# A 32-sample fusion model in one kernel: the memory's tables made beside a scatter, a four-wide convolution and a pair stage that divides earlier

## The chip, the cores and the metric

The kernel runs on one core of one Trainium2 chip. The metric is device time in microseconds; the medians compared are medians of timed runs, and a difference of more than about 0.2% can be told from none.

## The reference

The model takes 32 images and text, 273 tokens of 64 channels a sample, all in float32. The parts that this change touches:

```python
# L0_attn: a long convolution over the tokens, per channel
h1 = irfft(rfft(x) * rfft(K))[:, :L]            # K: one kernel of 273 taps per channel
# L0_ffn: 8 experts, two per token; w1, w3 of each expert
h = silu(x @ w1) * (x @ w3);  y = h @ w2
# L1_attn: every token against every token of its sample
A = sa[:, :, None] + sb[:, None, :] + einsum('bid,bjd->bij', P * wc, P)
itr = einsum('bij,bjd->bid', softmax(A, axis=2), P)
cat = concatenate([P, itr]);  z = tanh(cat @ w1 + b1)
r = sigmoid(cat @ w2 + b2);  f = sigmoid(cat @ w3 + b3);  h = h + r * P + f * z
# L1_ffn: a product-key memory, 8 heads of 4096 rows
q = x @ Wq;  scores, idx = top_k(...);  k = sum(scores * keys_table[idx]);  v = sum(scores * values_table[idx])
```

## The kernel before

The program is a row of stages, one after another: tokens, ssm_kernel, conv, mix, route, experts, merge, pair, keys, memory. Each stage has its own SBUF and PSUM tiles and semaphores (class Mem) and ends in a barrier of all engines. Within a stage each engine's instructions stand in the order in which the code writes them, and waits are on semaphores that the code counts by hand; nothing reorders them. DMAs that `sync` issues leave in that order too.

- **conv** (`stage_conv`): the convolution as matmuls with a Toeplitz operand (`toep`: 91 partitions, 64 channels, 273 columns). Per channel three matmuls (273, 182 and 91 columns) sum into 32 partitions of one PSUM bank, one partition for each sample; ACT copies each bank out (L520) and POOL stores eight channels at a time. Beside it w13, the experts' weights, is split into a high and a low part (L515, L492) and stored, and zeros are written over `xs`, the array of expert slots (L479).
- **route** (`stage_route`): router logits, two choices per token, counts and slot numbers in one chain on DVE; `placed` says that the slot numbers are there. Then POOL issues 156 indirect DMAs (L933), which scatter 112 rows of 256 bytes each into `xs`.
- **pair** (`stage_pairs`): 32 samples in a software pipeline. For one sample: R on POOL, scores on PE (`psA`, L1402), row maxima on DVE, exp on ACT, nine transposes on PE (`psT`), copies to `AT`, and `attend` (L1447), whose weights hold the sample's tokens beside ones, so that the row sums come out in the lower 64 partitions of `psI`. DVE takes the reciprocal of these sums over 64x273 (L1541) and multiplies (L1543); two gate matmuls, two tanh, a mix and a fold give h. Its normalization has its inverse root on POOL, in groups of four samples, and its scaling on ACT (L1498, three instructions a sample), eight samples late; three transposes and a copy turn it.
- **keys** (`stage_keys`): score weights from Wq and the product keys, and the table of each head times its projection: 8 heads of 2 MB in, 64 fp32 matmul instructions a head, copies by ACT and DVE in turn, 2 MB out (L1766 on POOL). The memory stage reads its results.

## Time and profile before

| | us |
|---|---|
| median of 3 timed runs (7866.49 to 7869.22) | 7866.61 |
| profiled execution, its own time | 7867.9 |
| its span in the trace | 7866.0 |

The profile has shares of the whole span by engine: PE 87%, DVE 68%, ACT 56%, POOL 10%. In its 40 slices of 197 us the first ten hold all stages ahead of the memory stage; PE's digits there are 5622497284, and 9 from then on. A stage ends where the last of its engines and DMAs ends, and so its time is read from its own timeline, not from the shares. A row of the timeline that begins with SPq is a DMA being issued, not one running.

### The profile page before, as it was taken

What the parts mean: (1) busy time and instruction counts of PE and PEld (TensorE: products, weight loads), DVE (VectorE), ACT (ScalarE), POOL (GpSimd) and SP (SyncE); (2) the same over time, 40 slices, a digit from 0 to 9 for tenths busy, and PEclk for the clock granted to TensorE, in tenths of its full rate; (3) what the DMA queues carried; (4) which work ended last, traced back from release to release, by engine and by line L of the source; (5) the groups of instructions that cost most, each with busy time, mean ns of one, the idle gap of its engine ahead of it and who ended that gap; (6) DMA issues with size and microseconds to landing.
All of it is one profiled execution on the core that took longest, in us unless ns stands there. A gap on an engine that the chain in (4) does not pass through costs nothing.

```text
span 7866.0 us, 117808 instructions
## 1 busy us (share of the span) xinstructions
PE 6804.6 (87%) x28237; PEld 4103.2 (52%) x28237; DVE 5368.1 (68%) x18397; ACT 4397.6 (56%) x8810; POOL 790.4 (10%) x1887
## 2 busy tenths in 40 slices
PE   5622497284999999999999999999999999999998
PEld 4311254163555555555555555555555555555555
DVE  2161254572777777777777777777777777777776
ACT  2120243151666666666666666666666666666665
POOL 2024302520000000000000000000000000000000
PEclk7555798596999999999999999999999999999999
DMA  4522243337111111111111111111111121111111
GB/s 141 138 66 41 84 129 97 75 83 254 47 36 36 50 39 39 38 48 37 39 40 49 39 35 48 39 38 39 50 36 37 39 50 38 39 39 45 39 38 45
DMA packets 375287, 460.03 MB, mean 58 GB/s; under 512 B 156767, under 2 KB 349567, under 8 KB 371664
## 3 DMA queue, kind: packets, MB, share of 16 engines
q1 hardware_dynamic: 353904, 405.41, 20.3%
q0 software_dynamic: 20704, 46.94, 2.0%
q8 instruction: 258, 4.23, 0.2%
q14 instruction: 421, 3.45, 0.1%
HBM read 234.23 MB, written 72.99 MB: 39 GB/s over the span
## 4 chain that ended last, share of the span: by engine, by line
PE 63%; DVE 7%; issue 3%; ACT 2%; DMA 0%; DVEq 0%; SPq 0%; POOL 0%; ACTq 0%; POOLq 0%
PE mem_ps_kv L1997 41%; PE mem_ps_z L1986 11%; PE mem_ps_c L2058 3%; DVE mem_wt L2237 3%; ACT mem_ex L2106 2%; PE mem_ps_c L2043 1%; PE mem_ps_s L2033 1%; DVE mem_ps_s L2260 1%; PE mem_ps_s L2043 1%; PE mem_ps_a L2025 1%; PE mem_ps_c L2050 1%; PE mem_ps_s L2050 1%; PE mem_ps_a L2013 1%; PE mem_ps_a L2012 1%; PE mem_ps_a L2018 1%
## 5 line engine op out<-in xcount | busy, mean ns | idle before, releaser
L1997 PE MATMUL mem_ps_kv<-mem_wt,mem_table 128*128 128x488 f32 x9216 | 4570.3, 577 | 80.7 <-DVE mem_wt L2237 61.9
L2106 ACT ACTIVATE mem_ex<-mem_ps_z,mem_lift 128x488 f32<-128x488 f32 x4608 | 3060.5, 665 | 1336.8 <-PE mem_ps_z L1986 1256.1
L2237 DVE SCALAR_TENSOR_TENSOR mem_wt<-mem_ps_z,mem_ex 128x488 f32<-128x488 f32 x4608 | 3042.9, 662 | 1029.0 <-ACT mem_ex L2106 879.9
L1986 PE MATMUL mem_ps_z<-mem_Zc,mem_pick 128*128 128x488 f32 x4610 | 3104.1, 673 | 28.4 <-issue 16.7
L1997 PEld LDWEIGHTS mem_ps_kv<-mem_wt,mem_table 128*128 128x128 f32 x9216 | 1698.4, 189 | 1086.0 <-DVE mem_wt L2237 544.7
L1986 PEld LDWEIGHTS mem_ps_z<-mem_Zc,mem_pick 128*128 128x128 f32 x4610 | 876.9, 190 | 751.0 <-issue 751.0
L2325 POOL TENSOR_TENSOR mem_cand<-mem_lists 122x64 f32<-122x64 f32 (+4 forms) x725 | 150.1, 241 | 4277.2 <-DVEq L2180 4277.2
L2058 PEld LDWEIGHTS mem_ps_c<-mem_vv,mem_PT 91*91 91x91 f32 x3108 | 294.6, 162 | 122.6 <-issue 122.6
L2058 PE MATMUL mem_ps_c<-mem_vv,mem_PT 91*91 91x64 f32 x3108 | 290.3, 243 | 1.7 <-ACT mem_PT L2127 1.7
L2277 DVE SCALAR_TENSOR_TENSOR mem_acc<-mem_ps_c,mem_sm,mem_acc 91x64 f32<-91x64 f32 x777 | 193.0, 274 | 118.4 <-PE mem_ps_c L2058 116.3
L2122 ACT ACTIVATE mem_pr<-mem_ps_c,mem_mx 91x91 f32<-91x91 f32 (+1 forms) x518 | 187.2, 364 | 130.7 <-DVEq L2267 130.7
L1159 DVE TENSOR_TENSOR moe_hh<-moe_sg,moe_ps 128x512 f32<-128x512 f32 x210 | 144.4, 687 | 160.2 <-ACT moe_sg L1123 154.7
L2175 DVE MATCH_REPLACE8 mem_rest<-mem_lists,mem_S 122x64 f32<-122x64 f32 x1166 | 234.6, 208 | 1.2
L2043 PE MATMUL mem_ps_c<-mem_ks,mem_xc 128*91 128x92 f32 (+1 forms) x1036 | 226.5, 341 | 2.4 <-DVE mem_ks L2253 2.4
L1123 ACT ACTIVATE moe_sg<-moe_ps 128x512 f32<-128x512 f32 x210 | 125.5, 598 | 180.7 <-PE moe_ps L1058 180.7
L2336 POOL TENSOR_TENSOR mem_S<-mem_S,mem_cut 122x256 f32<-122x256 f32 x145 | 88.8, 612 | 1352.1 <-DVEq L2212 1352.1
L2173 DVE MAX8 mem_lists<-mem_S 122x8 f32<-122x64 f32 x1168 | 200.3, 213 | 23.8 <-ACT mem_S L2091 7.5
L2177 DVE MAX8 mem_lists<-mem_rest 122x8 f32<-122x64 f32 x1160 | 200.8, 214 | 23.0 <-DVE mem_mx L2265 7.8
L2012 PE MATMUL mem_ps_a<-mem_score_w,mem_xs 128*122 128x128 f32 x584 | 168.0, 329 | 51.6 <-DVE mem_xs L2291 50.9
L1048 PE MATMUL moe_psx<-moe_ident,moe_xr 128*128 128x128 f32 x168 | 25.6, 275 | 211.6 <-DMA moe_xr<-xs 211.6
L2043 PEld LDWEIGHTS mem_ps_c<-mem_ks,mem_xc 128*91 128x91 f32 x1036 | 124.5, 161 | 123.5 <-issue 123.5
L1249 PE MATMUL merge_pst<-merge_ident,merge_x 112*64 112x112 f32 x78 | 17.2, 393 | 194.2 <-DVEq L1295 194.2
(304 smaller groups left out, 7334.5 us busy)
## 6 DMA issues: line engine op xcount, KB each, us to landing
mem_Zc<-mem_Zh SPq DMA_DIRECT2D x580, 122.0 KB
mem_Zc<-mem_Zl SPq DMA_DIRECT2D x580, 122.0 KB
mem_xc<-x3T_halves SPq DMA_DIRECT2D x518, 136.5 KB
moe_w<-w SPq DMA_DIRECT2D x42, 704.0 KB, 4.0
tok_patches<-in_patches SPq DMA_DIRECT2D x32, 588.0 KB, 5.3
keys_raw<-in_tableT SPq DMA_DIRECT2D x8, 2048.0 KB
table<-keys_new POOLq DMA_DIRECT2D x8, 2048.0 KB
mem_table<-table SPq DMA_DIRECT2D x32, 512.0 KB
```

The lines of the kernel that those rows point to most:

```text
L1986: mm(ps_z[(b * NT4 + n) % RING][:, 0:BLK], pick[:, n % NT8], Zc[:, b % 2, n // NT8], start=True, stop=True).then_inc(z_done, 1)
L1997: last = mm(ps_kv[b % 2][:, 0:BLK], table[:, n], wt[:, (b * NT4 + n) % RING], start=n == 0, stop=n == NT4 - 1)
L2012: mm(at, x, score_w[:, 0], start=True, stop=False)
L2043: last = mm(score_to[c], xc[:, k % 2, half, chunk(c)], ks[:, 0:even[c]], start=half == 0, stop=half == 1)
L2058: last = mm(ps_c[0:CP, c * C:(c + 1) * C], PT_at[jc, c], vv[:, jc, :], start=jc == 0, stop=jc == c)
L2106: run(ex[:, k], ps_z[k][:, 0:BLK], ACT.Exp, bias=lift[:, 0:1]).then_inc(ex_ready, 1)
L2122: run(pr[:, c, 0:(c + 1) * CP], score_at[c], ACT.Exp, bias=mx[:, c:c + 1], accum_out=sm[:, c:c + 1]).then_inc(e_ready, 1)
L2173: step(dve_a, nc.vector.max(li[:, 0:8], sc))
L2175: step(dve_a, nc.vector.match_replace(rest[:, c, p], li[:, 0:8], sc, -3e38))
L2177: step(dve_a, nc.vector.max(li[:, 8:16], rest[:, c, p]))
L2237: stt(wt[:, k], ps_z[k][:, 0:BLK], 0.0, ex[:, k], ALU.is_ge, ALU.mult).then_inc(wt_ready, 1)
L2277: step(dve_c, stt(at, ps_c[0:CP, c * C:(c + 1) * C], sm[:, c:c + 1], at, ALU.mult, ALU.add))
```

## The change

Three stages are rewritten and one is gone.

1. `stage_keys` is dropped as a stage. Its work stands in `stage_route`, behind that stage's own work on PE, ACT and DVE. PE's table matmuls wait for `placed`. The table stores are issued by SP, not by POOL. The zeros for `xs` are written in route too, in 12 DMAs ahead of the table's loads, and POOL's scatter waits for them.
2. `stage_conv` takes four channels in a round, each at its own 32 columns of the PE array (`tile_position`) and its own 32 partitions of one bank: 16 rounds, 16 copies of 128x273 on ACT in place of 64 of 32x273. DVE alone splits w13, in two halves. SP issues the stores of the results (16 DMAs), behind the loads, and the stores of w13 behind those.
3. `stage_pairs` has ACT's exp sum its rows (`accum_out`), and DVE inverts 91x3 sums and scales the three 91x273 pieces of `ex` ahead of the transposes. `attend` and the first gate have 64 output channels in place of 128. The reciprocal over 64x273 and its product become one copy. Scores run two samples ahead in place of one. The scaling of the normalization moves from ACT to POOL, which also spreads the root's 14 steps over four samples; scaling is 11 samples late and the last transposes 12 (before 8 and 9). Four loads of the same rows become one DMA with a broadcast source.

```diff
+                sp.dma_start(w13[:, pairs(j)], d["w13_raw"][:, pairs(j)]).then_inc(w_in[j], 16)
+            for g in range(NL):
+                sp.wait_ge(taken, (g + 1) * PER)
+                for k in range(SIDE):
+                    to = d["conv"][:, g * PER * SIDE:(g + 1) * PER * SIDE].rearrange("b (m k) t -> k b m t", k=SIDE)[k]
+                    sp.dma_start(to, y[k * NB:(k + 1) * NB, g * PER:(g + 1) * PER]).then_inc(stored, 16)
             for n, (t, ready) in enumerate(((high, high_ready), (low, low_ready))):
+                sp.wait_ge(ready, 2)
                 for half in range(2):
                     sp.dma_start(d["w13"][half * E // 2:(half + 1) * E // 2, n * C:(n + 1) * C].rearrange("q c f -> c q f"),
+                                 t[half * C:(half + 1) * C].bitcast(F32)).then_inc(split_out, 16)
...
+            for j in range(2):
+                v.wait_ge(w_in[j], 16)
+                nc.vector.tensor_copy(high[:, pairs(j)], w13[:, pairs(j)]).then_inc(high_ready, 1)
+                v.wait_ge(high_ready, j + 1)
+                nc.vector.tensor_tensor(low[:, pairs(j)], w13[:, pairs(j)], high[:, pairs(j)].bitcast(F32), ALU.subtract)\
                     .then_inc(low_ready, 1)
 
         @block.tensor
...
+                    for k in range(SIDE):
+                        h = r * SIDE + k
+                        last = nc.tensor.matmul(ps[r % BANKS][k * NB:(k + 1) * NB, 0:TOK - c * CP], x[:, :, c, h],
+                                                toep[:, h, c * CP:TOK], start=c == 0, stop=c == CH - 1,
+                                                tile_position=(0, k * NB))
                 last.then_inc(summed, 1)
 
         @block.scalar
...
+            sp.wait_ge(clear_ready, 1)
+            slots = d["xs"].rearrange("(k p r) e -> k p (r e)", k=CLEARS, p=128)
+            for k in range(CLEARS):
+                sp.dma_start(slots[k], clear[:]).then_inc(cleared, 16)
+            sp.dma_start(wq[:], d["wq_pk"]).then_inc(loaded, 16)
+            sp.dma_start(keys[:], d["pk_keys"]).then_inc(loaded, 16)
+            sp.dma_start(proj[:], d["head_proj"]).then_inc(loaded, 16)
+            for h in range(2):
+                sp.dma_start(raw[:, h], d["tableT"][h]).then_inc(raw_in[h], 16)
...
+            for j in range(2):
+                sp.dma_start(d["score_w"][:, j * C:(j + 1) * C].rearrange("h c l k -> c h (l k)"),
+                             both_keys[:].bitcast(F32).rearrange("c h l k -> c h (l k)")).then_inc(score_out, 16)
+            for h in range(HEADS):
+                for k in range(2):
+                    sp.wait_ge(taken[k], (h + 1) * QUADS // 2)
+                sp.dma_start(d["table"][h], new[:, h % 2]).then_inc(new_out[h % 2], 16)
+                if h + 2 < HEADS:
+                    sp.dma_start(raw[:, h % 2], d["tableT"][h + 2]).then_inc(raw_in[h % 2], 16)
             sp.wait_ge(listed, 48)
...
+            pe.wait_ge(scaled, 1)
+            pe.wait_ge(placed, 1)
+            for h in range(HEADS):
+                pe.wait_ge(raw_in[h % 2], h // 2 * 16 + 16)
...
+        def take(eng, which, copy):
+            for h in range(HEADS):
+                if h >= 2:
+
+                    eng.wait_ge(new_out[h % 2], h // 2 * 16)
+                for g in range(which, QUADS, 2):
+                    at = h * QUADS + g
+                    eng.wait_ge(projected, at + 1)
+                    copy(new[:, h % 2, 4 * g:4 * g + 4].rearrange("p a b -> p (a b)"), pst[at % 4][:, 0:512])\
+                        .then_inc(taken[which], 1)
...
             g.wait_ge(rows_in, 48)
+            g.wait_ge(cleared, CLEARS * 16)
             g.wait_ge(placed, 1)
...
+                sp.dma_start(over[0:C, b], d["x2T"][s].unsqueeze(1).broadcast_to((C, 4, TOK)))\
+                    .then_inc(left_in[b], 16)
+                sp.dma_start(xx[C:128, b], d["x2T"][s]).then_inc(left_in[b], 16)
+                sp.dma_start(x[:, b], d["x2"][s]).then_inc(rest_in[b], 16)
...
             for i in range(NB + TAIL_LAG):
                 if sample(i):
                     turn(i)
-                if sample(i + 1):
-                    scores(i + 1)
                 if sample(i - 1):
                     gates(i - 1)
+                if sample(i + 2):
+                    scores(i + 2)
                 if sample(i - TAIL_LAG):
                     tail(i - TAIL_LAG)
...
+                    ins = run(ex[:, s % EX, c, :], psA[:, c, 0:TOK], ACT.Exp, bias=low[:, s % 2, c:c + 1],
+                              accum_out=total[:, s % EX, c:c + 1])
                 ins.then_inc(ex_ready, 1)
...
+            def invert(s):
+                v.wait_ge(ex_ready, s + 1)
+                nc.vector.reciprocal(total[:, s % EX], total[:, s % EX]).then_inc(inverted, 1)
+                v.wait_ge(inverted, s + 1)
+                for c in range(CH):
+                    ins = nc.vector.tensor_scalar(ex[:, s % EX, c], ex[:, s % EX, c], total[:, s % EX, c:c + 1], None,
+                                                  ALU.mult)
+                ins.then_inc(probs_ready, 1)
+
+            def copy_it(s):
                 v.wait_ge(it_done, s + 1)
+                nc.vector.tensor_copy(x_it[C:128, s % IN], psI[C:128, it_cols]).then_inc(it_ready, 1)
...
 
             maxima(0)
+            invert(0)
+            maxima(1)
             for i in range(NB + 3):
                 if sample(i - 1):
-                    divide(i - 1)
+                    copy_it(i - 1)
                 if sample(i - 3):
                     add(i - 3)
                 if sample(i):
                     copy_turned(i)
                 if sample(i + 1):
-                    maxima(i + 1)
+                    invert(i + 1)
+                if sample(i + 2):
+                    maxima(i + 2)
...
+            def scale(s):
+                g, k = divmod(s, GROUP)
+                g_.wait_ge(pool_root, (g + 1) * STEPS)
+                g_.wait_ge(x_turned, max(s - 1, 0))
+                for c in range(CH):
+                    ins = ts(x3[:, s % 2, c, :], h[:, s % KEEP_H, c, :], mv[:, g % 4, k, c, 0:1],
+                             root[:, g % 2, k, c:c + 1], ALU.subtract, ALU.mult)
+                ins.then_inc(normed, 1)
+
+            for s in range(3):
+                left(s)
+            for i in range(NB + TAIL_LAG):
+                if sample(i + 3):
+                    left(i + 3)
+                if sample(i - SCALE_LAG):
+                    scale(i - SCALE_LAG)
+                g, part = divmod(i - ROOT_LAG, GROUP)
+                if 0 <= g < NB // GROUP:
+                    for n in range(part * STEPS // PARTS, (part + 1) * STEPS // PARTS):
+                        root_step(g, n)
 
```

`stage_keys` and its code are removed, `w_z` is 64 columns wide, and the list of stages has no `stage_keys`.

How the instructions stand. On PE at the start of the convolution (`conv_ps0` is the first PSUM bank), before:

```order
L504 MATMUL conv_ps0<-conv_toep,conv_x 32x273
L504 MATMUL conv_ps0<-conv_toep,conv_x 32x182
L504 MATMUL conv_ps0<-conv_toep,conv_x 32x91
L504 MATMUL conv_ps1<-conv_toep,conv_x 32x273
L504 MATMUL conv_ps1<-conv_toep,conv_x 32x182
L504 MATMUL conv_ps1<-conv_toep,conv_x 32x91
```

and now, at the same place:

```order
L514 MATMUL conv_ps0<-conv_toep,conv_x 32x273 x4
L514 MATMUL conv_ps0<-conv_toep,conv_x 32x182 x4
L514 MATMUL conv_ps0<-conv_toep,conv_x 32x91 x4
L514 MATMUL conv_ps1<-conv_toep,conv_x 32x273 x4
L514 MATMUL conv_ps1<-conv_toep,conv_x 32x182 x4
L514 MATMUL conv_ps1<-conv_toep,conv_x 32x91 x4
```

Four matmuls of different channels now stand next to one another and write four strips of one bank.

On SP in the route stage, from the rows to be scattered (`route_rows`) on, before:

```order
L810 DMA route_number<-in_route_number 1x42
L813 DMA route_rows<-x 112x26x64 x3
L815 DMA share<-route_share 112x156
L817 DMA pos<-route_pos 112x156
L819 DMA owner<-route_owner_i 1x42
```

and now:

```order
L861 DMA route_rows<-x 112x26x64 x3
L865 DMA xs<-route_clear 128x896 x12
L866 DMA route_wq<-in_wq_pk 32x1024
L867 DMA route_keys<-in_pk_keys 32x1024
L868 DMA route_proj<-in_head_proj 128x1024
L870 DMA route_raw<-in_tableT 128x4096 x2
L872 DMA share<-route_share 112x156
L874 DMA pos<-route_pos 112x156
L876 DMA owner<-route_owner_i 1x42
L879 DMA score_w<-route_both_keys 64x9x256 x2
L884 DMA table<-route_new 128x4096
```

The zeros and the first two tables (`route_raw`) now stand between the rows and the three small results. The table stores, which POOL issued before, follow on SP.

On DVE, one sample in the middle of the pair stage, before:

```order
L1541 RECIPROCAL pair_inv<-pair_psI 64x273
L1543 TENSOR_TENSOR pair_x_it<-pair_psI,pair_inv 64x273
L1550 TENSOR_TENSOR pair_h<-pair_psI,pair_hin 91x192
L1537 COPY pair_AT<-pair_psT 91x364
L1531 TENSOR_REDUCE pair_low<-pair_psA 91x2
L1531 TENSOR_REDUCE pair_low<-pair_psA 91x1
L1562 BN_STATS pair_stats<-pair_h 91x6 x3
```

and now:

```order
L1656 COPY pair_over<-pair_psI 64x273
L1663 TENSOR_TENSOR pair_h<-pair_psI,pair_hin 91x192
L1643 COPY pair_AT<-pair_psT 91x364
L1647 RECIPROCAL pair_total<-pair_total 91x3
L1650 TENSOR_SCALAR pair_ex<-pair_ex,pair_total 91x273 x3
L1637 TENSOR_REDUCE pair_low<-pair_psA 91x2
L1637 TENSOR_REDUCE pair_low<-pair_psA 91x1
```

The division now stands ahead of the maxima of a later sample and no longer between `attend` and the gates; `pair_over` is the tile that holds what were `x_it` and its fellows.

## Rows read from the trace of the kernel before

**Rows 1.** timeline around the keys stage (start us, us, engine, line, what; [idle before])
```profile
1771.03 0.33 SPq L1693 DMA_DIRECT2D keys_wq<-in_wq_pk  x1
...
1792.77 0.66 POOL L1766 DMA_DIRECT2D table<-keys_new  x1 [31.82 <-DVE keys_new L1736]
...
1883.98 0.34 SPq L1901 DMA_DIRECT2D mem_ex<-in_key_pick  x1
```

**Rows 2.** DMA queues from 1770 to 1885 us: packets, MB, share of 16 engines
```profile
q1 hardware_dynamic: 2583, 18.77, 44.5%
q0 software_dynamic: 1152, 16.78, 34.8%
```

**Rows 3.** timeline of the scatter, first and last of 156, and the next stage
```profile
683.61 1.02 POOL L933 DMA_INDIRECT xs<-route_rows,route_pos  x1 [63.74 <-DVEq L911]
...
879.61 0.94 POOL L933 DMA_INDIRECT xs<-route_rows,route_pos  x1 [0.30 <-issue]
885.56 0.22 SPq L1024 DMA_DIRECT2D moe_owner<-owner  x1
```

**Rows 4.** DMA queues from 683 to 884 us
```profile
q0 software_dynamic: 4992, 4.48, 8.4%
```

**Rows 5.** groups by line: the convolution's matmuls (busy us, mean ns | idle before)
```profile
L504 PE MATMUL conv_ps<-conv_toep,conv_x 91*32 91x273 f32 (+2 forms) x384 | 116.8, 510 | 23.7 <-DMA conv_toep<-krev 23.1 <-ACT conv_y L520 0.6
```

**Rows 6.** timeline of the convolution stage
```profile
245.97 16.26 PE L504 MATMUL conv_ps<-conv_toep,conv_x 91*32 91x273 f32 x52 [23.08 <-DMA conv_toep<-krev]
...
288.62 1.38 ACT L515 ACTIVATE conv_high<-conv_w 128x1408 fp32r<-128x1408 f32 x1 [12.93 <-DMA conv_w<-in_w_raw]
...
363.44 0.39 ACT L520 ACTIVATE conv_y<-conv_ps 32x273 f32<-32x273 f32 x1 [1.43 <-PE conv_ps L504]
...
368.76 0.34 SPq L641 DMA_DIRECT2D mix_ident<-in_ident  x1
```

**Rows 7.** stretches of conv and of route (PEclk: granted clock; DMA share; GB/s)
```profile
277.00:297.00 20.00, 19.41 (x64) 10.39 (x63) 6.26 (x4) 8.23 (x15) 0.49 (x1) 0.50 0.95 379
297.00:325.00 28.00, 28.00 (x95) 15.73 (x94) 0.00 (x0) 5.70 (x15) 0.98 (x2) 0.50 0.89 236
650.00:683.00 33.00, 17.55 (x82) 15.29 (x81) 17.65 (x31) 0.88 (x2) 0.00 (x0) 0.50 0.04 5
```

**Rows 8.** one sample of the pair loop: timeline of PE and DVE
```profile
1641.97 0.70 PE L1422 MATMUL pair_psI<-pair_x_it,pair_w_z 128*128 128x273 f32 x2 [0.81 <-DVE pair_h L1550]
...
1645.42 1.86 DVE L1541 RECIPROCAL pair_inv<-pair_psI 64x273 f32<-64x273 f32 x1 [1.02 <-PE pair_psI L1447]
...
1645.94 1.55 PE L1402 MATMUL pair_psA<-pair_R,pair_x_one 128*91 128x273 f32 x6
...
1647.31 0.45 DVE L1543 TENSOR_TENSOR pair_x_it<-pair_psI,pair_inv 64x273 f32<-64x273 f32 x1
...
1648.29 0.70 PE L1422 MATMUL pair_psI<-pair_x_it,pair_w_z 128*128 128x273 f32 x2 [0.81 <-DVE pair_h L1550]
```

**Rows 9.** six samples of the pair loop
```profile
1641.00:1679.00 38.00, 33.16 (x205) 25.19 (x204) 30.91 (x79) 22.76 (x60) 8.55 (x29) 1.00 0.42 101
```

**Rows 10.** timeline of the pair stage's end
```profile
1746.57 1.86 DVE L1541 RECIPROCAL pair_inv<-pair_psI 64x273 f32<-64x273 f32 x1 [1.02 <-PE pair_psI L1447]
...
1756.00 0.31 DVE L1569 BATCH_NORM_AGGREGATE pair_mv<-pair_stats 91x2 f32<-91x6 f32 x3
...
1767.00 0.39 ACT L1506 ACTIVATE pair_x3T<-pair_psX 64x273 f32<-64x273 f32 x1 [0.82 <-PE pair_psX L1430]
```

**Rows 11.** groups by line: nearest operations to the new ones
```profile
L2122 ACT ACTIVATION_READ_ACCUMULATOR mem_pr<-mem_ps_c,mem_mx 91x1 f32 x518 | 99.4, 192 | 0.0
...
L162 DVE TENSOR_SCALAR mix_new_x<-mix_new_h,mix_norm_mv 91x64 f32<-91x64 f32 x96 | 22.1, 305 | 0.3
...
L1598 POOL TENSOR_SCALAR pair_R<-pair_xx,pair_itr 128x273 f32<-128x273 f32 x32 | 18.6, 582 | 89.5 <-PE pair_psA L1402 62.8 <-DMA pair_x_one<-x2T 26.7
...
L1752 DVE TENSOR_SCALAR keys_proj<-keys_proj 64x1024 f32<-64x1024 f32 x1 | 0.7, 685 | 19.5 <-DMA keys_proj<-in_head_proj 19.5
```

More of the change, by code:

```diff
@@ L487, in _ @@
+            sp.wait_ge(stored, NL * SIDE * 16)
+            sp.wait_ge(split_out, 64)
         @block.vector
         def _(v):
[L489 to L492 removed]
+            for j in range(2):
[3 more added lines that the diff above has]
+                nc.vector.tensor_tensor(low[:, pairs(j)], w13[:, pairs(j)], high[:, pairs(j)].bitcast(F32), ALU.subtract)\
@@ L748 @@
 PADDED = NBLK * BLK
+HEADS = 8
+NK = 64
+DK = 32
+TOPK = 16
+NT4 = NK * NK // 128
+ROWS = [(i, TOPK // (i + 1)) for i in range(5)]
+NCAND = sum(w for _, w in ROWS) + 3 * 2 + 8
+FLOOR = 87.0
+LIFT = 40.0
+SLACK = 2.0 ** -21
+HIDDEN = -1e30
+NT8 = NT4 // 4
+XPARTS = 6
+XPART = PADDED // XPARTS
+SPAN = NBLK * NT4 // NB
+LATE = 3
+LEAD = 20
+KEEP = 2
+SPREAD = 18
+A_BROADCAST, A_SCORES, A_COPY = 1, 2, 4
+A_LISTS = ((5, 6, 7, 8), (9, 10, 11, 12), (13, 15, 16, 17))
+A_SIZE = 18
+A_BEST = ((20, 21), (22, 23), (24, 25))
+A_CUT, A_LOWER, A_TURN, A_TERMS, A_SUM, A_HIGH, A_INVERT, A_LOW, A_SPREAD = 26, 27, 28, 28, 29, 30, 30, 31, 31
+C_HIGH, C_LOW, C_COPY_V, C_SCORES = 0, 1, 2, 3
+C_MAX, C_NEGATE, C_EXP = (5, 6, 7), 7, (8, 8, 9)
+C_TURN, C_COPY_P, C_ATTEND = 10, (12, 13), 14
+C_INVERT, C_ADD = 12, (16, 16, 17)
 def stage_route(nc, d):
@@ L854, in _ @@
             nc.scalar.activation(e2[:], den[:], ACT.Exp).then_inc(ex_ready, 1)
+            for k in range(2):
+                act.wait_ge(done, k + 1)
+                nc.scalar.activation(both_keys[:, 4 * k:4 * k + 4, 0], ps_k[k][:].rearrange("c h p k -> c h (p k)"),
+                                     ACT.Copy).then_inc(copied, 1)
+            act.wait_ge(lowered, 1)
+            nc.scalar.activation(both_keys[:, HEADS, 0], ps_k[0][:, 0].rearrange("c p k -> c (p k)"), ACT.Copy)\
+                .then_inc(copied, 1)
+            take(act, 0, lambda out, in_: nc.scalar.activation(out, in_, ACT.Copy))
         @block.vector
@@ L925, in _ @@
             v.sem_inc(shared, 1)
+            v.wait_ge(loaded, 48)
+            ts(proj[0:C], proj[0:C], C ** -0.5, None, ALU.mult).then_inc(scaled, 1)
+            for k in range(3):
+                to = slice(4 * k, 4 * k + 4) if k < 2 else slice(HEADS, HEADS + 1)
+                full = ps_k[k][:] if k < 2 else ps_k[0][:, 0:1]
+                v.wait_ge(copied, k + 1)
+                tt(both_keys[:, to, 1], full.rearrange("c h p k -> c h (p k)"),
+                   both_keys[:, to, 0].bitcast(F32), ALU.subtract).then_inc(lowered, 1)
+            take(v, 1, nc.vector.tensor_copy)
         @block.gpsimd
@@ L1508, in _ @@
             exps(0)
+            exps(1)
             for i in range(NB + TAIL_LAG):
@@ L1619, in invert @@
-                sync(2 + 4 * 3)
-                tt(term[:], mv[:, g % 2, :, :, 0], y, ALU.mult).then_inc(pool_root, 1)
-                sync(STEPS)
-                ts(shift[:, g % 2], term[:], -1.0, None, ALU.mult).then_inc(rooted, 1)
-            left(0)
-            left(1)
-            for i in range(NB + 3):
-                if sample(i + 2):
-                    left(i + 2)
-                if i % GROUP == 2 and i >= GROUP + 2:
-                    invert(i // GROUP - 1)
-HEADS = 8
-NK = 64
```

366 lines of the change are left out of this document (120 added, 246 removed).

## The prediction, written before the changed kernel had run

> **What bounds the kernel now.** The first view is the page's first part: PE is busy for 87% of the span, and nearly all of that is the memory stage, which the change does not touch. So the change is priced in the stages ahead of it, which run one after another. For each I read the timeline at both of its ends (what is issued first, what ends last), then the wait that ends last within it. Four stages matter.
>
> The keys stage runs from the first DMA at 1771.03 to the memory stage's first at 1883.98, 112.95 us in all [rows 1]. In it the DMA queues are busy for 44.5 + 34.8 = 79.3% of 115 us, that is 91 us of all 16 engines [rows 2]: it is a stage of transfers.
>
> The scatter runs from 683.61 to 879.61, 156 indirect DMAs at 1.264 us apart, each about 0.94 us of POOL, and the next stage begins at 885.56 [rows 3]. The scatter's own packets took 8.4% of 201 us, 17 us of 16 engines [rows 4]. POOL's issue bounds it, and the transfer engines stand nearly empty.
>
> The convolution's matmuls are busy for 116.8 us, 1.82 us for each of 64 channels [rows 5], from 245.97 until the last copy at 363.44; the next stage begins at 368.76 [rows 6]. From 297 to 325 PE is busy throughout at a granted clock of 0.50, 1.2 GHz [rows 7], and the last copy waits for PE: PE bounds the tail, transfers had bounded the start.
>
> In the pair stage a sample takes 6.32 us (1641.97 to 1648.29). PE idles 0.81 us of it for DVE's h, DVE idles 1.02 us for `attend`, and between them lie the reciprocal's 1.86 and the product's 0.45 [rows 8]: a ring through both engines.
>
> **The keys stage goes: -113 us.** All of 112.95 us leaves its place, with one barrier. What it costs in its new place depends on the scatter as a cover. The first two tables are loaded ahead, PE starts when `placed` and the scaling of the projections are done, some 6 us behind 683.61. A head is 4.2 MB of transfers, 91/8 = 11.4 us, and 64 matmul instructions of 128 columns. The convolution's average 182 columns took 116.8/384 = 0.304 us at the lower clock [rows 5], so 128 columns take 0.214 there and a head 13.7 us, half of that at the upper clock. So I take 14 to 16 us a head, 8 heads 112 to 128 us, and the last table is out at 800 to 820, with about 60 us of cover left. Engine time too has room: 91 + 17 = 108 us in 196. The zeros for `xs` (5.5 MB) are queued in front; at 236 to 379 GB/s [rows 7] they take 15 to 23 us, behind the rows to be scattered, which are in by about 651 (a DMA share of 0.04 from 650 to 683 [rows 7]), so they end at 666 to 674, before 683.61. SP's three small results now queue behind the tables; nobody in the stage waits for them but its end. I add 2 us for the scatter, with bounds 0 and 12.
>
> **The convolution: -48 us.** Four channels in a round. If the four strips run at once, a round costs about what one channel cost, 1.82 us, and 16 rounds take 29 us; I take 2.2 us, since 24 weight loads stand in a round where six stood. No row shows strips side by side, so the bounds are 1.82 us and 4 x 1.82 = 7.3 us a round.
> The page "TensorE: Matmul & The Clock Gate" of the Trainium skill, Part 3 on row and column tiling, tells of 2.38 times for three column tiles. By that alone the 64 channels would take 49 us, and the stage would end some 5 us later than in my sum.
> With the short rounds PE is no longer last. The Toeplitz rows come in four parts; the first is 0.8 MB larger than before, so PE starts 3 to 5 us later, at 250. The later parts set the pace until about 280, and four rounds more end at 289 to 291. The split of w13 becomes what ends last: w13 is there at 288.62 [rows 6], as before, since the same bytes stand ahead of it. DVE's subtraction took 6.26 us for four of 1408 columns [rows 7], 3.1 for 2816. Its copy of 2816 costs 1.6 us at the rate of the 64x1024 scaling (0.685) [rows 11] and 3.1 at one column a cycle. So high is ready at 291 to 294, low 3 us on. Then come 5.8 MB of stores; 236 to 379 GB/s [rows 7] give 15 to 24 us. I take 22, as their rows are short: 315 to 316. From the last copy to the next stage it took 368.76 - 363.83 = 4.9 us [rows 6], most of which also lies behind these stores: the mix stage starts at 320. The gain is 48 us, with bounds 40 and 56. ACT loses its share of the split and 48 of 64 copies; both were beside PE and are worth nothing.
>
> **The pair stage: -16 us.** The ring loses 1.86 + 0.45 us and gains a copy of 64x273, about 0.43: 4.4 us are left. That is less than PE's own work, 6.32 - 0.81 = 5.5 us a sample, which the change leaves nearly alone, since 64 output channels in place of 128 stream the same 273 columns. PE becomes the bound. DVE: 30.91/38 of 6.32 is 5.14 us a sample [rows 9]; less 2.31, plus the copy 0.43, a small reciprocal 0.17 and three scalings of 91x273. These lie between 0.30 (91x64 with two pointers took 0.305) and 0.52 (one column a cycle); at 0.40 the sum is 4.6 us, at most 5.0. ACT loses three scalings and gains three accumulator reads at 0.192 [rows 11]: 3.79 - 1.1 + 0.6 = 3.3 us. POOL: R took 0.58 for 273 columns with two pointers [rows 11], so each 64-column scaling is at most that: 0.58 + 1.74 + 1.0 for the root, 3.3 us. None reaches 5.5. With a wait here and there I take 5.6 us, bounds 5.4 and 6.1.
> So 31 steps save 31 x 0.72 = 22 us. The start loses about 4: scores, exp, division and a second scores stand ahead of the first `attend`, most of it on a cold PE. The end, 1746.57 to 1771 now, of which 11 us lie behind the last statistics (1756.00 to 1767.00) [rows 10], loses 1.9 of ring but gains four scalings and the root in turns on one engine: 1 to 3 us longer. Sum -16, bounds 0 and -23. SP issues four loads a sample in place of seven; it was not late.
>
> **The sum.** The profiled execution took 7867.9, 1.3 over the median of 7866.6. 7867.9 - 113 - 48 - 16 + 2 = 7692.9, so a median of 7692.
>
> **Rivals.**
> *The strips run one after another.* Then the round is 7.3 us and PE ends at 250 + 117 = 367; SP has queued both w13 stores behind the last results, and 22 us of stores and 5 us follow: 395 or so against 368.76. That is 76 us more than forecast, 7768. For it: no row shows strips at once, and the change does not do what it says. Against: separate columns and separate PSUM partitions share no result. 7%.
> *The tables crowd the scatter.* A scatter op is 4992/156 = 32 packets, two an engine, at 0.054 us each; a table packet takes 34.8% x 16 x 115 / 1152 = 0.556 us [rows 2, 4]. If engines take turns by packet, an op needs 2 x (0.556 + 0.054) = 1.22 us, just under the 1.264 at which POOL makes them: no loss. If they take turns row by row (seven an engine), an op needs 4.3 us; while the tables move, some 78 us, 18 ops pass in place of 62, and if POOL cannot run ahead 44 x 1.26 = 55 us are lost: 7747. 10%.
> The page "DMA: Bandwidth & Descriptors", section on queues, rings and completion order, of the Trainium skill says that an engine goes round its queues packet by packet; by that rule this rival falls, and no row of before has both kinds of traffic at once.
> *The pair stage stays a ring.* DVE's maxima now come behind the scaling, and exp behind them; if PE waits for either, a sample takes 6.1 us: 7707. Against: the scores are needed a whole sample later than before. 14%.
> *Slower than before.* Each indirect DMA gets dearer to issue while other engines and SP load the memory. From a spacing of 1.264 + 175/156 = 2.39 us on, held for all 156, the whole gain is gone; at 2.5 us the time is 7692 + 193 = 7885. For it: POOL's 0.94 us was only seen beside idle queues. Against: POOL issued a 2 MB store in 0.66 us beside full ones [rows 1], and the tables move for well under 196 us. 2%.
>
> **Chances.** My forecast has 67%, with a range of its own from 7678 (every bound good but the stores' rate) to 7712. With the pair ring's 14% the range from 7676 to 7728 holds 8 in 10. About 0.2%, 16 us, can be told from no change. All cases but the last end below it: faster 0.97, same 0.01, slower 0.02.
>
> **What would show it.** Right: no stage between the last pair DMA and the memory's first; the last table store at 800 to 830 and the 156th scatter within 12 us of 880; a convolution round of 1.8 to 3 us and a mix stage that starts near 320 behind the w13 stores; PE's first gate matmul 5.4 to 5.8 us apart in the pair stage, with DVE idle about 1 us a sample. Wrong: rounds of 7 us; a scatter spacing over 1.3 us while tables move; a table store after 880; zeros for `xs` that land after 684; a sample of 6 us or more.

## The result and the profile after

The changed kernel takes 7691.56 us (median of 4 runs, 7685.48 to 7693.89) against 7867.91 of the kernel before (4 runs, 7866.49 to 7869.49): 0.9775 of it, 95% interval 0.9758 to 0.9792. The forecast was 7692. The sum came out, but two of its terms missed by 10 and 6 us with opposite signs, so the stages have to be looked at one by one. The experiments of the next section stand in the same table. Each stage's length, from its first DMA to the next stage's first, in all profiled executions (us):

```
                     conv    mix  route experts merge  pair   keys  memory    span
before              142.4  257.4  259.4  437.9  210.4  237.1  113.0 5982.0  7866.0
changed              84.1  257.0  260.4  437.8  211.2  226.8    -   5983.4  7687.4
zeros_in_conv        97.1  256.9  259.8  438.7  210.3  226.4    -   5987.3  7702.8
toep_in_eight        84.6  257.1  260.1  438.1  210.2  227.1    -   5985.3  7690.1
x_first              81.8  256.8  259.8  437.4  210.3  227.1    -   5983.7  7685.2
loads_as_before      95.4  257.2  259.9  437.4  209.9  226.9    -   5978.7  7691.9
strips_in_turn      112.0  256.9  260.0  437.3  210.1  227.0    -   5985.4  7716.5
keys_own_stage       84.9  256.8  259.2  438.0  210.2  226.7  115.0 5987.5  7805.5
pair_of_before       84.2  257.1  260.1  437.6  210.2  237.4    -   5976.9  7691.2
pair_wide            83.4  257.1  259.9  438.2  210.4  219.0    -   5980.5  7675.6
drain_on_dve         84.5  257.2  260.2  438.5  210.3  219.0    -   5984.7  7683.6
w13_beside_scatter   55.1  256.9  268.1  438.3  210.4  227.3    -   5977.7  7660.9
w13_act_and_pieces   57.5  256.5  261.2  437.4  210.0  226.7    -   5980.4  7657.7
all_four             57.2  256.6  261.1  438.0  210.5  211.1    -   5984.5  7643.3
```

Where its code is the same, a stage ahead of the memory stage repeats within about 1.5 us. The memory stage, the same code in all, spreads from 5976.9 to 5987.5, for a reason that is not shown. So a gain of 8 or 10 us is read from its stage; the median of four runs barely tells it.

The timeline of the changed kernel, SP's first DMA of the mix stage, route's zeros, its last two table stores, the first and last indirect DMA of the scatter, and the first DMAs of the next stage and of the memory stage:

```profile
310.81 0.36 SPq L637 DMA_DIRECT2D mix_ident<-in_ident  x1
...
587.74 15.45 SPq L865 DMA_DIRECT2D xs<-route_clear  x12
...
625.34 1.03 POOL L1052 DMA_INDIRECT xs<-route_rows,route_pos  x1 [63.88 <-DVEq L1020]
...
716.47 8.02 SPq L884 DMA_DIRECT2D table<-route_new  x2
...
821.90 0.94 POOL L1052 DMA_INDIRECT xs<-route_rows,route_pos  x1 [0.30 <-issue]
...
828.17 0.25 SPq L1143 DMA_DIRECT2D moe_owner<-owner  x1
...
1704.00 0.37 SPq L1888 DMA_DIRECT2D mem_ex<-in_key_pick  x1
```

The scatter runs 57.5 us behind the stage's start (57.4 before) for 196.6 us (196.0 in [rows 3]), an operation still takes 0.94 us with 0.30 ahead of it, and its wait ended with `placed` (DVE's queue), not with the zeros: from 620 to 624 us the queues moved nothing (0 GB/s). The issue of the last table is over at 724.5, 97 us before the scatter's last operation, and a table store took 7.0 to 13.4 us from issue to landing. The keys and the zeros together cost their new place 1.0 us.

The convolution in the changed kernel, PE, ACT's first two copies, and DVE's split of w13 in its two halves:

```profile
246.56 22.60 PE L514 MATMUL conv_ps<-conv_toep,conv_x 91*32 91x273 f32 x288 [23.31 <-DMA conv_x<-xn]
...
248.77 0.41 ACT L524 ACTIVATE conv_y<-conv_ps 128x273 f32<-128x273 f32 x1 [74.79 <-PE conv_ps L514]
...
250.59 0.40 ACT L524 ACTIVATE conv_y<-conv_ps 128x273 f32<-128x273 f32 x1 [1.41 <-PE conv_ps L514]
...
274.19 2.08 DVE L498 CAST conv_high<-conv_w 128x2816 fp32r<-128x2816 f32 x1 [50.46 <-DMA conv_w<-in_w_raw]
...
279.75 1.62 DVE L498 CAST conv_high<-conv_w 128x2816 fp32r<-128x2816 f32 x1
...
284.52 3.52 SPq L489 DMA_DIRECT2D w<-conv_low  x2
```

A round of four channels takes 1.82 us (248.77 to 250.59), what one channel took [rows 5], at the same granted clock of 0.50. PE is through at 279, and the stores of w13 end the stage, as forecast. But w13's halves were there at 274.2 and by 279.8, not at 288.6 [rows 6], and so everything behind came some 9 us early (the mix stage at 310.8 in place of 320).

One sample of the pair stage in the changed kernel: first two weight loads (PEld) with an idle time of 0.41 us, then PE's rows.

```profile
1640.55 0.80 PEld L1528 LDWEIGHTS pair_psT<-pair_ident,pair_ex 91*91 91x91 f32 x9 [0.41 <-issue]
...
1642.21 0.30 PEld L1538 LDWEIGHTS pair_psR<-pair_over,pair_w_rf 128*128 128x128 f32 x2 [0.41 <-issue]
```

```profile
1640.55 0.96 PE L1528 MATMUL pair_psT<-pair_ident,pair_ex 91*91 91x91 f32 x9
1641.64 0.65 PE L1536 MATMUL pair_psI<-pair_over,pair_w_z 128*64 128x273 f32 x2
1642.21 0.73 PE L1538 MATMUL pair_psR<-pair_over,pair_w_rf 128*128 128x273 f32 x2
1642.78 1.54 PE L1516 MATMUL pair_psA<-pair_R,pair_over 128*91 128x273 f32 x6
1644.15 0.40 PE L1544 MATMUL pair_psX<-pair_ident,pair_x 91*64 91x91 f32 x3
1644.39 0.62 PE L1551 MATMUL pair_psI<-pair_fold,pair_both 128*91 128x64 f32 x6
1644.95 1.60 PE L1561 MATMUL pair_psI<-pair_AT,pair_x 91*64 91x273 f32 x6
1646.48 0.96 PE L1528 MATMUL pair_psT<-pair_ident,pair_ex 91*91 91x91 f32 x9
```

No PE row has an idle time: the ring is gone, where [rows 8] had 0.81 us of waiting for DVE's h. Yet a sample takes 5.93 us (1640.55 to 1646.48). The same rows in the kernel before, beside those of [rows 8]:

```profile
1642.51 0.62 PE L1424 MATMUL pair_psR<-pair_x_it,pair_w_rf 128*128 128x273 f32 x2
1642.97 0.40 PE L1430 MATMUL pair_psX<-pair_ident,pair_x 91*64 91x91 f32 x3
1643.78 1.60 PE L1447 MATMUL pair_psI<-pair_AT,pair_one_x 91*128 91x273 f32 x6
1645.22 0.89 PE L1414 MATMUL pair_psT<-pair_ident,pair_ex 91*91 91x91 f32 x9
```

From each start to the next, the transposes take 1.09 us (0.72 before, where the scores of [rows 8] followed them), the second gate 0.57 (0.46), `attend` 1.53 (1.44). The scores take 1.37, where their 1.55 stood ahead of a wait before. PE's own work has grown from 5.5 to 5.9 us.

### The profile page after: what moved, and what is told of

It reads as the page before. It is cut to its first block, busy times and chain, and to the rows that moved or that the text cites. A ratio compares the mean times of both kernels' runs of the same rounds, so it can differ in the third digit from the quotient of the medians.

```text
span 7687.4 us, 117805 instructions
## 1 busy us (share of the span) xinstructions
PE 6728.8 (88%) x28237; PEld 4044.7 (53%) x28237; DVE 5340.6 (69%) x18493; ACT 4363.3 (57%) x8758; POOL 846.0 (11%) x1950
## 4 chain that ended last, share of the span: by engine, by line
PE 66%; DVE 6%; issue 3%; ACT 2%; DMA 0%; SPq 0%; DVEq 0%; POOL 0%; ACTq 0%; POOLq 0%
PE mem_ps_kv L1984 43%; PE mem_ps_z L1973 12%; PE mem_ps_c L2045 3%; DVE mem_wt L2224 2%; ACT mem_ex L2093 2%; PE mem_ps_c L2030 1%; PE mem_ps_s L2020 1%; DVE mem_ps_s L2247 1%; PE mem_ps_s L2030 1%; PE mem_ps_a L2012 1%; PE mem_ps_c L2037 1%; PE mem_ps_a L2000 1%; PE mem_ps_s L2037 1%; PE mem_ps_a L1999 1%; PE mem_ps_a L2005 1%
## 5 line engine op out<-in xcount | busy, mean ns | idle before, releaser
L1984 PE MATMUL mem_ps_kv<-mem_wt,mem_table 128*128 128x488 f32 x9216 | 4575.6, 578 | 76.8 <-DVE mem_wt L2224 58.3
L1973 PE MATMUL mem_ps_z<-mem_Zc,mem_pick 128*128 128x488 f32 x4610 | 3106.0, 674 | 28.8 <-issue 17.1
L2247 DVE CUSTOM_DVE_ANT_0 mem_ps_c<-mem_ps_c,mem_tri 91x91 f32<-91x91 f32 (+1 forms) x518 | 154.9, 299 | 47.0 <-PE mem_ps_s L2030 41.7
```

Of the source, the lines that this page charges most:

```text
L1973: mm(ps_z[(b * NT4 + n) % RING][:, 0:BLK], pick[:, n % NT8], Zc[:, b % 2, n // NT8], start=True, stop=True).then_inc(z_done, 1)
L1984: last = mm(ps_kv[b % 2][:, 0:BLK], table[:, n], wt[:, (b * NT4 + n) % RING], start=n == 0, stop=n == NT4 - 1)
L2247: step(dve_c, nc.vector.tensor_tensor_reduce(out=score_at[c], in0=score_at[c], in1=tri[:, c, 0:(c + 1) * CP], scale=1.0, scalar=-3e38, op0 ...
```

## Experiments

**The keys by themselves.** `keys_own_stage` puts the keys back behind the pair stage.

```diff
-            ... keys' loads, matmuls, copies and stores in stage_route
+    stage_merge, stage_pairs, stage_keys, stage_memory
```

> The changed kernel with the keys as a stage of their own again behind the pair stage, and nothing of them in route; the zeros stay in route. Theory A (the tables are wholly hidden beside the scatter): the route stage takes 259.5 to 260.5 us as with them (260.35), the scatter's spacing stays 1.25 us, and the total is 7691.6 + 113 = 7803 to 7806. Rival B (they cost the scatter or the memory stage something): route or memory gets shorter by 2 us or more, and the total is below 7802.

Measured: 7795.40 us (7791.91 to 7807.26). Route 259.2 us without the tables and 260.4 with them, the scatter 195.98 against 196.56 us, keys 115.0. By its stages A holds to 1.2 us: the tables are hidden. The median lies 104 us above the changed kernel, 8 below A and in the range of rival B, but neither route nor the memory stage got shorter by the 2 us that B needs, and the runs are 15 us apart, as the memory stage's spread allows. Traffic and issue together slowed POOL by no more than 0.6 us in 196.

**The strips.** `strips_in_turn` only exchanges two loops.

```diff
-                for c in range(CH):
-                    for k in range(SIDE):
+                for k in range(SIDE):
+                    for c in range(CH):
```

> The changed kernel with the two loops of a convolution round exchanged: the three matmuls of one channel (one strip of 32 columns) stand together, then those of the next, so that neighbours use the same strip. Same work, same result. Theory A (strips run side by side only where neighbours in PE's order use different ones, since PE issues in order): overlap is left only where a strip changes, a round takes 4.5 to 7.3 us in place of 1.82, PE ends at 320 to 365, and the mix stage begins 20 to 60 us later than 310.8, total 7712 to 7750. Rival B (each strip has a queue of its own): a round stays at 1.82 us and the time at 7691 within 3.

Measured: 7717.12 us; ACT's copies, one a round, in its timeline:

```profile
252.47 0.40 ACT L524 ACTIVATE conv_y<-conv_ps 128x273 f32<-128x273 f32 x1 [78.42 <-PE conv_ps L514]
256.19 0.40 ACT L524 ACTIVATE conv_y<-conv_ps 128x273 f32<-128x273 f32 x1 [3.32 <-PE conv_ps L514]
```

A round takes 3.72 us, twice the 1.82 of the changed kernel and half of 4 x 1.82. Rival B falls: order matters. A's direction holds, with the time in its range, and its bound of 4.5 us a round does not: more overlaps than the place where a strip changes, and how is not shown. The order of two loops is worth 28 us of convolution stage.

**Why w13 came early.** Four kernels, each with one difference of the loads undone, the last with all but the zeros.

```diff
 zeros_in_conv
+            for k in range(4):
+                sp.dma_start(slots[k], zeros[:])      # behind the load of w13; none in route
 toep_in_eight
-            4 loads of 16 channels
+            8 loads of 8 channels
 x_first
+            sp.dma_start(x[:], d["xn"]...)            # ahead of the first Toeplitz load
 loads_as_before
+            x first, 8 loads of 8 channels, w13 in one DMA
```

> The changed kernel, but the 5.5 MB of zeros for xs are written in the convolution stage again, by SP behind the load of w13, and no longer in route. The convolution stage gained 10 us more than predicted; in the changed kernel w13's first half landed at 274.2 and its second by 279.8, against 288.6 for the whole before, and the mix stage began at 310.8. Theory A (the zeros shared the engines and held w13 and its stores back): w13's last half lands at 285 to 290, the mix stage begins 320 to 326, total 7700 to 7708. Rival B (it is the way in which the Toeplitz rows are loaded): w13 lands by 280 as before; the zeros only delay its stores, if at all, the mix stage begins 311 to 318. Under both the route stage keeps its length, 260.4 us, within 1 us.

> The changed kernel with the Toeplitz rows in 8 DMAs of 8 channels in place of 4 of 16, same bytes and same rows of 1092 bytes, same waits. From 240 to 260 us the queues moved 170 to 178 GB/s before and 232 to 237 in the changed kernel. Theory A (zeros): rate and stage stay, mix begins at 311 within 1.5 us. Rival B (the number of loads sets the rate): 170 to 180 GB/s again from 240 to 260, w13 lands 8 to 12 us later, mix begins 319 to 323, total 7699 to 7704.

> The changed kernel with the tokens x loaded ahead of the first Toeplitz part, as before, in place of behind it. Of three differences in the convolution's loads two are tried: neither the zeros nor the number of parts moved the landing of w13 (274 to 281), and the rate from 248 to 258 us, where only Toeplitz rows travel, was 234 and 235 GB/s with them, against 170 before. Theory A (the order of x and the Toeplitz rows sets the rate): 170 to 185 GB/s from 248 to 258, w13's first half lands at 284 or later, mix begins at 318 to 323. Rival B (it does not; what is left is w13 in one piece or where the arrays lie): w13 lands within 2 us of 274.2 and mix begins within 2 us of 310.8.

> The changed kernel with the loads of the convolution stage as before in every respect: x first, eight Toeplitz parts, w13 in one DMA; only the zeros are missing behind them. Each of these alone left the rate from 248 to 258 us at 214 to 245 GB/s (170 before). Theory A (x first and eight parts together set the rate): 165 to 185 GB/s again from 248 to 258, w13 lands at 286 to 290, mix begins at 321 to 326. Rival B (nothing in this stage's loads does; it is where arrays lie in memory, or what went before): 214 to 245 GB/s, w13 lands at 278 to 282, and mix begins 312 to 317, since DVE's split starts only when all of w13 is there.

Measured: 7699.99, 7690.53, 7688.50 and 7696.03 us. The stretch of 248 to 258 us, in which only Toeplitz rows travel, in the kernel before, the changed kernel, `toep_in_eight`, `x_first` and `loads_as_before` (busy times of PE, PEld, DVE, ACT, POOL; granted clock, DMA share, GB/s):

```profile
248.00:258.00 10.00, 10.00 (x33) 5.38 (x32) 0.00 (x0) 2.33 (x6) 0.00 (x0) 0.50 0.90 170
```

```profile
248.00:258.00 10.00, 10.00 (x140) 7.43 (x136) 0.00 (x0) 2.05 (x5) 0.00 (x0) 0.50 0.90 234
```

```profile
248.00:258.00 10.00, 9.57 (x132) 6.10 (x128) 0.00 (x0) 2.36 (x5) 0.00 (x0) 0.50 0.90 217
```

```profile
248.00:258.00 10.00, 9.93 (x132) 7.29 (x128) 0.00 (x0) 2.22 (x5) 0.00 (x0) 0.50 0.90 245
```

```profile
248.00:258.00 10.00, 7.58 (x96) 5.57 (x96) 0.00 (x0) 1.72 (x4) 0.00 (x0) 0.50 0.90 181
```

The engines are busy for the same 0.90 in all five, so what differs is how long a row of 1092 bytes takes. Two more kernels with four parts repeat the changed kernel's 234 (`zeros_in_conv` 235, `strips_in_turn` 233). Neither eight parts (217) nor x first (245) alone brings the slow rate back: `toep_in_eight` goes as its theory A has it, at a rate 17 GB/s lower, and `x_first` as its rival B. Both together do (181). The third difference of `loads_as_before`, w13 in one DMA, is issued only behind that stretch:

```profile
262.13 4.27 SPq L481 DMA_DIRECT2D conv_w<-in_w_raw  x1
...
285.92 1.86 DVE L499 CAST conv_high<-conv_w 128x2816 fp32r<-128x2816 f32 x1 [62.50 <-DMA conv_w<-in_w_raw]
```

w13 is then there at 285.92, PE waits 1.8 to 3.4 us for rows between its four groups of rounds, and the mix stage starts 95.4 us behind the convolution's start: theory A of `loads_as_before`. Why that pair of conditions makes a row slower stays open; each kernel has one trace here.

`zeros_in_conv` misses on its mechanism. The stage was 13 us longer, as theory A has it, but w13's halves came at 273.1 and 278.8, as rival B has it. SP's timeline tells where the 13 us went:

```profile
262.99 30.88 SPq L491 DMA_DIRECT2D conv<-conv_y  x16
293.93 1.39 SPq L495 DMA_DIRECT2D w<-conv_high  x2
```

SP is held for 30.9 us in issuing the 16 stores of results behind 5.5 MB of zeros (19.95 us in the changed kernel), and w13's stores are issued at 293.9 in place of 281.4. PE was through there at 278, as in the changed kernel, so SP did not wait for results. The zeros would have cost a stage that transfers bound; in route they cost 0.6 us at most (259.8 without them, 260.4 with).

**The pair stage as a whole.** `pair_of_before` takes that one stage from the kernel before.

```diff
-def stage_pairs(nc, d):   # of the changed kernel
+def stage_pairs(nc, d):   # of the kernel before, with its 128-wide w_z
```

> The changed kernel with the pair stage of the kernel before, all else changed. The two traces put the pair stage at 237.1 us before and 226.8 now. Theory A (the stages add up): 10.3 us more, total 7700 to 7704. Rival B (the pair stage also pays through what stands around it, so that its own 16 us predicted are there but hidden elsewhere): 5 us or less, or 14 or more.

Measured: 7689.23 us (7681.84 to 7694.03), which reads as rival B, no difference. The stage itself took 237.4 us, 10.7 more than in the changed kernel and near theory A's 10.3, and the memory stage of that execution 5976.9, 6.5 less. The gain is shown by the stage's own length, 237.1 and 237.4 us in the old form against 226.4 to 227.3 in every trace of the new one, and not by the medians.

**PE's 0.4 us.** `pair_wide` gives `attend` and the first gate 128 output channels again, 64 of them zeros.

```diff
-                mm(psI[C:128, it_cols], w_z[:], x_it[:, s % IN], start=True, stop=True)
+                mm(psI[:, it_cols], w_z[:], x_it[:, s % IN], start=True, stop=True)
...
-                    ins = mm(psI[C:128, it_cols], x[:, s % IN, j, :], AT[...])
+                    ins = mm(psI[:, it_cols], x[:, s % IN, j, :], AT[...])   # x is 128 wide, left half zero
```

> The changed kernel, but in the pair stage attend and the first gate have 128 output channels again (64 of them zeros), the columns streamed being the same 273. In the changed kernel a sample takes 5.92 us of a PE that never idles, 0.4 us more than the 5.5 of PE work that I took from before; PE's weight load stands idle 0.41 us, put down to issue, ahead of the transposes and again ahead of the second gate, which both follow a 64-wide matmul. Theory A (after a matmul on half the columns a full-width weight load isn't made ahead): the two idle times go, a sample takes 5.3 to 5.55 us, the stage is 11 to 17 us shorter, total 7675 to 7681. Rival B (PE's own streaming sets it): a sample stays at 5.9 us and the total at 7691 within 3. Rival C (another ring comes next): 5.6 to 5.8 us with idle time of PE for DVE, total 7682 to 7689.

Measured: 7680.44 us, pair stage 219.0 us, 7.8 less. Its timeline:

```profile
1600.36 0.70 PE L1536 MATMUL pair_psI<-pair_over,pair_w_z 128*128 128x273 f32 x2 [0.29 <-DVE pair_h L1663]
1600.67 0.42 PEld L1538 LDWEIGHTS pair_psR<-pair_over,pair_w_rf 128*128 128x128 f32 x2
...
1604.65 0.95 PEld L1528 LDWEIGHTS pair_psT<-pair_ident,pair_ex 91*91 91x91 f32 x9
1604.88 0.89 PE L1528 MATMUL pair_psT<-pair_ident,pair_ex 91*91 91x91 f32 x9
...
1606.05 0.70 PE L1536 MATMUL pair_psI<-pair_over,pair_w_z 128*128 128x273 f32 x2 [0.29 <-DVE pair_h L1663]
```

Both idle times of 0.41 us are gone, and the weights of the transposes are loaded 0.23 us ahead of their first matmul (1604.65 and 1604.88; both at 1640.55 in the changed kernel). PE's work is 5.69 - 0.29 = 5.40 us, near the 5.5 of [rows 8]. A sample takes 5.69: rival C, a new ring through DVE's h gives 0.29 back, while the total, 7680.44, lies in theory A's range. The 64 more output columns cost nothing; leaving them out had cost 0.5 us a sample. The rows behind the two late weight loads hold 0.3 of it (transposes 1.09 against 0.88 without the wait, second gate 0.57 against 0.46); the other 0.2 lies in the fold, `attend` and the first gate, and why is not shown. Width and place of the outputs were changed together, so which of the two decides is not shown either. The page "TensorEngine Tiling (Array Packing)" of the Trainium skill, section on key properties, says that changing the tiling mode drains the engine; the trace agrees where outputs begin at partition 64 (0.41 us). The 64-wide transposes into `psX`, partitions 0 to 63, show no idle time behind them.

**The end of the pair stage.** `drain_on_dve`:

```diff
+            for s in range(24, NB):
+                ...                                    # DVE: wait for the root, x_turned and normed
+                    ins = nc.vector.tensor_scalar(x3[:, s % 2, c, :], h[...], mv[...], root[...], ALU.subtract, ALU.mult)
...
-                if sample(i - SCALE_LAG):
+                if 0 <= i - SCALE_LAG < 24:
```

> The changed kernel, but the normalization's scaling of the last eight samples is done by DVE, which is idle then, in place of POOL. From the last copy of attend's result to the memory stage took 30.55 us in the changed kernel (24.46 before, with the reciprocal in it). Theory A (POOL bounds the drain, 1.67 us a sample and the root's steps between): DVE takes 0.9 us a sample, PE's transposes and ACT's copy 1.3, and the stage ends 7 to 10 us earlier, total 7682 to 7685. Rival B (the copies and stores of the last samples bound it): under 3 us earlier, 7689 or more.

The end on POOL in the changed kernel, and on DVE and ACT in this one:

```profile
1686.83 0.20 POOL L1727 TENSOR_TENSOR pair_term<-pair_root 91x12 f32<-91x12 f32 x1
1687.02 1.69 POOL L1741 TENSOR_SCALAR pair_x<-pair_h,pair_mv,pair_root 91x64 f32<-91x64 f32 x3
...
1692.28 6.72 POOL L1741 TENSOR_SCALAR pair_x<-pair_h,pair_mv,pair_root 91x64 f32<-91x64 f32 x12
```

```profile
1690.64 0.76 DVE L1711 TENSOR_SCALAR pair_x<-pair_h,pair_mv,pair_root 91x64 f32<-91x64 f32 x3 [0.45 <-PE pair_psX L1545]
...
1692.99 0.39 ACT L1614 ACTIVATE pair_x3T<-pair_psX 64x273 f32<-64x273 f32 x1 [0.81 <-PE pair_psX L1545]
1694.20 0.39 ACT L1614 ACTIVATE pair_x3T<-pair_psX 64x273 f32<-64x273 f32 x1 [0.81 <-PE pair_psX L1545]
```

Measured: 7680.86 us, 1.1 below theory A's range; pair stage 219.0, 7.8 less, inside its 7 to 10. From the last copy of `attend`'s result to the memory stage it is 22.8 us (1676.04 to 1698.9), 30.55 in the changed kernel. POOL bounded the drain, at 1.67 us a sample and with the root's steps between; now PE and ACT do, at 1.21.

**More beside the scatter.** Some 85 us of cover were left behind the last table's landing, and w13's stores ended the convolution stage. `w13_beside_scatter`:

```diff
-            sp.dma_start(w13...); split; stores            # in stage_conv
+            sp.dma_start(w13, d["w13_raw"]).then_inc(w_in, 16)      # in stage_route, behind the last table
+            nc.vector.tensor_copy(high.bitcast(F32R), w13)
+            nc.vector.tensor_tensor(w13.bitcast(F32R), w13, high, ALU.subtract)
```

> The changed kernel, but w13 (2.9 MB) is loaded, split by DVE and stored (5.8 MB) in the route stage behind the tables, and no longer in the convolution stage. Theory A (the scatter covers what stands beside it until it ends; the last table is out at about 737 and the scatter at 823, and w13 needs 12 + 10 + 25 us): the route stage keeps its 260.4 us, the convolution stage ends with the stores of its results, 285 to 290 in place of 310.8, total 7666 to 7672. Rival B (the stores or DVE slow POOL's issue or end late): route is longer by 5 us or more, total 7676 or more. Rival C (the convolution's own stores, waiting for SP's issue, bound its end): mix begins later than 295.

Measured: 7665.19 us. The convolution stage is 29.0 us shorter, more than theory A's 21 to 26. Route is 7.7 us longer, as in rival B, whose total of 7676 or more is not reached. By the trace it is DVE, and not the stores, that held POOL:

```profile
707.72 3.54 POOL L1046 DMA_INDIRECT xs<-route_rows,route_pos  x1 [0.30 <-issue]
708.05 3.10 DVE L1035 CAST route_new<-route_raw 128x5632 fp32r<-128x5632 f32 x1 [15.18 <-DMA route_raw<-in_w_raw]
...
711.18 6.03 DVE L1037 TENSOR_TENSOR route_raw<-route_raw,route_new 128x5632 fp32r<-128x5632 f32 x1
711.57 6.46 POOL L1046 DMA_INDIRECT xs<-route_rows,route_pos  x1 [0.30 <-issue]
```

Two indirect DMAs, 0.94 us elsewhere, last until DVE's instruction is done. The page "SBUF — State Buffer" of the Trainium skill, section on the two sides of SBUF, says that DVE and GpSimd share a pair of ports as an exclusive lock, held for a whole instruction, by a DVE operation with two SBUF inputs only against a GpSimd operation that reads SBUF. For the copy the trace agrees (3.54 us beside 3.10), and the subtraction, with two SBUF inputs, held this indirect DMA too (6.46 beside 6.03). DVE's copies of the tables come from PSUM, and beside them POOL kept its 1.25 us. The second kernel tries that reason.

```diff
-            nc.vector.tensor_copy(high.bitcast(F32R), w13)
+            nc.scalar.activation(high.bitcast(F32R), w13, ACT.Copy)
-            nc.vector.tensor_tensor(w13.bitcast(F32R), w13, high, ALU.subtract)
+            the same in 8 instructions of 704 columns
```

> As w13_beside_scatter, where two of POOL's indirect DMAs took 3.54 and 6.46 us in place of 0.94 while DVE copied (3.10 us) and subtracted (6.03 us) 5632 columns in SBUF, 8.1 us in all, and the route stage was 7.7 us longer. Here ACT makes the high part and DVE subtracts in 8 pieces of 704 columns. Theory A (DVE holds what POOL needs for the whole of an instruction that works in SBUF, and gives it back between instructions; ACT does not): no indirect DMA over 2 us, those beside the pieces 1.0 to 1.8 us, the route stage 261 to 265 us in place of 268.1, total 7658 to 7663. Rival B (pieces back to back hold it as one long one does): one of 6 us or more again, route 266 us or more. Rival C (traffic, not DVE, held POOL): route stays at 268.

```profile
712.98 4.90 ACT L954 ACTIVATE route_new<-route_raw 128x5632 fp32r<-128x5632 f32 x1 [16.04 <-DMA route_raw<-in_w_raw]
...
717.91 6.53 DVE L1040 TENSOR_TENSOR route_raw<-route_raw,route_new 128x704 fp32r<-128x704 f32 x8 [19.97 <-ACT route_new L954]
719.14 1.29 POOL L1051 DMA_INDIRECT xs<-route_rows,route_pos  x1 [0.30 <-issue]
```

Measured: 7660.22 us, route 261.2. Four indirect DMAs beside the pieces take 1.29 to 1.30 us, and those beside ACT's instruction the usual 0.94: theory A.

**All of it.**

> The changed kernel with w13 beside the scatter (high part by ACT, subtraction in pieces), the 128-wide attend and first gate, and the last eight samples' scaling on DVE. If the stages add up as the traces of the single edits have them: 29 us less in the convolution stage, 1 to 5 more in route, 7.9 and 7.8 less in the pair stage, so 7691.6 - 41 = 7650, 7645 to 7656. Rival: the two edits of the pair stage share their gain (the drain begins no earlier on POOL), pair stage 214 us or more, and 7656 or more.

Measured, 5 runs: 7643.40 us (7641.65 to 7645.55), 0.9716 of the kernel before, 95% interval 0.9703 to 0.9729, and 48 us below the changed kernel. Its pair stage takes 211.1 us, 15.7 less: the two edits add up (7.8 + 7.8), and the rival falls. The time is 2 us under the expected range. From the convolution's start to the memory stage it is 42.8 us less, near the 41 expected; the rest of the 48 lies outside these stages.

## Why the prediction was right, and where it was not

- **Keys, -113 + 2.** Right in mechanism and size: 113.0 us gone, 1.0 us more in route. I had heads at 14 to 16 us and the last table at 800 to 820. The stores come in pairs some 25.5 us apart, 12.8 us a head, near the 11.4 of the transfers alone, and the last is issued by 724.5 in a stage that starts 58 us earlier (783 on the old scale). The cover was larger than priced.
- **Convolution, -48, bounds 40 and 56: measured -58.3, outside the bounds.** The step that failed is that w13 is there at 288.62, "as before, since the same bytes stand ahead of it". The bytes were the same; the rate was not (170 and 234 GB/s). `loads_as_before` restores the rate, and its mix stage starts 95.4 us behind the stage's start, 93.6 in my sum (320 against 226.4). Why the rate differs is open. Smaller misses: a round is 1.82 us, not 2.2, and PE starts at 246.6, not 250; neither was on the path to the end. At the rate that the sum names (0.685 us for 1024 columns), DVE's copy of 2816 is 1.9 us and not 1.6; it took 2.1 and 1.6. The page "TensorE: Matmul & The Clock Gate" of the Trainium skill, Part 3, tells of 2.38 times for three column tiles; here four strips took the time of one channel, 4.0 times.
- **Pair, -16, bounds 0 and -23: measured -10.3.** The ring was gone and PE the bound, as forecast. The step that failed is that the change "leaves nearly alone" PE's own 5.5 us, "since 64 output channels in place of 128 stream the same 273 columns": with 64 channels the weight loads behind these matmuls are late twice a sample, and PE's work is 5.9. Nor did the ring stay at its 4.4 us: once PE's work is 5.40, in `pair_wide`, PE waits for DVE's h and a sample takes 5.69, by a wait that the 4.4 left out. The first samples, without the transposes of the tail, take 5.69, the others 5.92; from first to last it is 17.1 us saved, not 22. The start lost 0.7 us, not 4. The end, "1 to 3 us longer", is 6.1 longer: I counted four scalings behind the last root, and not that POOL enters the drain with samples queued, each at 1.7 us and the root's steps between.
- **Rivals.** Strips one after another: no. Tables that crowd the scatter, and dearer issue: no, the scatter's 156 operations took 0.6 us more. What does make that issue dear is DVE working in SBUF, not traffic, and the changed kernel has no such instruction there longer than 0.8 us. A pair stage that stays a ring: no, but it becomes one once PE is at 5.4 us.
- That 7692 met 7691.56 is luck. Against its terms the convolution came out 10.3 us lower, the keys 1.0 lower and the pair stage 5.7 higher; the stages whose code did not change were 1.6 us longer in sum; and the changed kernel's median lies 2.1 us above its profiled execution, where I had put it 1 below.

## What to carry to other kernels

Put transfers beside a stage that one engine's issue bounds, and ask of every companion whether it works in SBUF on DVE while POOL issues indirect DMAs. When output channels are dropped from a matmul whose outputs start in the upper half, look at the weight load that follows it before counting on the work to stay the same. A transfer term needs the rate of its own stretch with the order and number of DMAs in mind: "same bytes ahead" fixes the amount, not the time; and when the total agrees, still read the stages.
